# Attention and expert convolutions on eight cores: the group matrix made on chip, the last image's mixing begun by ScalarE, and all orders of work arranged anew

## The edit

The group matrix is no longer loaded: GpSimd fills it and cuts the blocks with two `affine_select`s. The load of the vectors waits for the first tile of x. The first weights are split into high and low parts for keys and for queries apart, keys first, and earlier on VectorE and ScalarE. For the last image ScalarE makes the first product of each of the two chains of experts (even and odd) for each layer, and VectorE goes on in steps of two experts instead of four. The tables are arranged anew.

```diff
-WARM = (13, 1, 6, 1, 0)
+WARM = (12, 2, 8, 1, 0)
...
-MERGE = ("pool", "pool", "pool", "dve", "dve", "pool", "dve", "none")
+MERGE = ("pool", "pool", "pool", "dve", "dve", "dve", "dve", "none")
...
-            for at in (0, C):
-                sp.dma_start(w_stage[:, :, at:at + P], wqkv[:, :, at:at + P]).then_inc(w_first_loaded, 16)
+            for at in (C, 0):
+                sp.dma_start(w_stage[:, :, at:at + P], wqkv[:, :, at:at + P]).then_inc(w_first_loaded[at], 16)
...
+            nc.gpsimd.memset(gavg[:, :], 1 / (GROUP * SUBSETS)).then_inc(gavg_set, 1)
+            for n, sign in enumerate((1, -1)):
+                pool.wait_ge(gavg_set, n + 1)
+                nc.gpsimd.affine_select(out=gavg[:, :], in_=gavg[:, :], pattern=[[-sign * GROUP, P // GROUP], [0, GROUP]], compare_op=ALU.is_ge, fill=0.0,
+                                        base=(GROUP - 1) * n, channel_multiplier=sign).then_inc(gavg_set, 1)
...
-            pe.wait_ge(gavg_loaded, 16)
+            pe.wait_ge(gavg_set, 3)
...
+            def begin_mix(part):
+
+                act.wait_ge(rw_chain, B)
+                for e in range(2):
+                    act.wait_ge(ex_loaded[e], 16)
+                    nc.scalar.activation(sums_of_last(part)[e], expert_part(part, e), ACT.Copy, scale=rw[:, e:e + 1]).then_inc(mix_begun, 1)
...
-            nc.scalar.dma_start(gavg[:, :], group_avg).then_inc(gavg_loaded, 16)
+            act.wait_ge(x_loaded[0][0], 16)
             nc.scalar.dma_start(vec[:, :], vecs).then_inc(norm_loaded, 16)
+            act.wait_ge(w_first_loaded[C], 16)
+            nc.scalar.activation(w_part(w_hi[:, :, :], W_KEYS), w_part(w_stage, W_KEYS), ACT.Copy).then_inc(w_hi_ready, 1)
             act.wait_ge(aff, 3)
             high_part(0, 0, x0_high)
-            act.wait_ge(w_first_loaded, 32)
-            nc.scalar.activation(w_part(w_hi[:, :, :], W_FIRST), w_part(w_stage, W_FIRST), ACT.Copy).then_inc(w_hi_ready, 1)
+            act.wait_ge(w_first_loaded[0], 16)
+            nc.scalar.activation(w_part(w_hi[:, :, :], W_QUERIES), w_part(w_stage, W_QUERIES), ACT.Copy).then_inc(w_hi_ready, 1)
...
             def mix_last(step):
 
-                i, (part, half) = B - 1, divmod(step, 2)
...
+                part, pair = divmod(step, E // 2 - 1)
+                sums = sums_of_last(part)
+                n = MIXED * part
+                if pair == 0:
+                    dve.wait_ge(mix_begun, 2 * part + 2)
...
-                for e in range(E // 2 * half, E // 2 * half + E // 2):
-                    if e < 2:
-                        nc.vector.tensor_scalar(sums[e], ex[e][:, c0:c1], rw[:, e:e + 1], None, ALU.mult).then_inc(tail_chain, 1)
-                    else:
...
+                for e in (2 * pair + 2, 2 * pair + 3):
+                    wait(dve, tail_chain, n + e - 3 if pair else 0)
+                    nc.vector.scalar_tensor_tensor(out=sums[e % 2], in0=expert_part(part, e), scalar=rw[:, e:e + 1], in1=sums[e % 2],
+                                                   op0=ALU.mult, op1=ALU.add).then_inc(tail_chain, 1)
...
             for c in range(CC):
                 stats(0, c)
+                if c == 1:
+                    dve.wait_ge(w_hi_ready, 1)
+                    first_low(W_KEYS)
                 job("gna", 0, c, place(("gna", 0, c)))
...
+                if c == 1:
+                    dve.wait_ge(w_hi_ready, 2)
+                    first_low(W_QUERIES)
                 job("gnb", 0, c, place(("gnb", 0, c)))
...
-            dve.wait_ge(w_hi_ready, 1)
-            nc.vector.tensor_tensor(w_part(w_lo[:, :, :], W_FIRST), w_part(w_stage, W_FIRST), w_part(w_hi[:, :, :].bitcast(F32), W_FIRST),
-                                    ALU.subtract).then_inc(dve_set, 1)
```

VectorE's order at the end, from `WORK` (mixl is one step of `mix_last`):

```diff
-     (0, "rlast", 1, 1), (0, "nlast", 1, 0), (0, "nlast", 1, 1), (0, "proj", 1, 0), (0, "gates", 1, 0), (0, "mixl", 1, 0), (0, "mixl", 1, 1),
-     (0, "plast", 1, 0), (0, "proj", 1, 1), (0, "plast", 1, 1), (0, "mixl", 1, 2), (0, "mixl", 1, 3), (0, "conv3", 0, 0), (0, "conv3", 0, 1),
-     (0, "conv3", 0, 2), (0, "conv3", 0, 3), (0, "mixl", 1, 4), (0, "mixl", 1, 5), (0, "conv3", 1, 0), (0, "conv3", 1, 1), (0, "conv3", 1, 2),
...
+     (0, "nlast", 1, 0), (0, "sumo", 1, 2), (0, "rlast", 1, 1), (0, "proj", 1, 0), (0, "nlast", 1, 1), (0, "gates", 1, 0), (0, "mixl", 1, 0),
+     (0, "mixl", 1, 1), (0, "mixl", 1, 2), (0, "plast", 1, 0), (0, "proj", 1, 1), (0, "plast", 1, 1), (0, "mixl", 1, 3), (0, "mixl", 1, 4),
+     (0, "mixl", 1, 5), (0, "mixl", 1, 6), (0, "conv3", 0, 0), (0, "conv3", 0, 1), (0, "conv3", 0, 2), (0, "conv3", 0, 3), (0, "mixl", 1, 7),
+     (0, "mixl", 1, 8), (0, "conv3", 1, 0), (0, "conv3", 1, 1), (0, "conv3", 1, 2), (0, "conv3", 1, 3), (0, "conv3", 1, 4), (0, "conv3", 1, 5),
```

More of the change, by code:

```diff
@@ L74 @@
 SCORE_PARTS = [(kt, part) for kt in range(KT) for part in range(4 if kt < WHOLE else 3)]
-LANES = ("SSSSFSSSSSFSFSSFSSFSSSSSSSSFSSFSSF", "FSFSSFSSSSSFSSSSSSFSFSSSFSSSFSSSSS")
+LANES = ("SSSSFSSSSFSSSFSSSSSSFSSSFFSSSSSFSF", "FSFSSSFSSSSFSSSSSFSFSSSSSFSSFSSSSS")
 FILLS = 2 * NH * QT
@@ L95 @@
     {0: [("pv", 0, 0), ("comp", 0, 0), ("gna", 1, 0)], 1: [("gnb", 1, 0), ("pv", 0, 1), ("z", 0, 0)], 2: [("pv", 0, 2), ("qk", 1, 0), ("v", 1, 0),
[2 rows of a table removed]
[L98 to L103, removed]
-)
@@ L108 @@
[L108 to L111, removed]
[2 rows of a table added]
+    {0: [("qk", 1, 5), ("proj", 0, 0), ("pv", 1, 0), ("proj", 0, 1), ("qk", 1, 6), ("proj", 0, 2), ("proj", 0, 3), ("z", 1, 0)], 1: [("router", 0, 0),
+     ("qk", 1, 7), ("pv", 1, 1), ("z", 1, 1)], 2: [("pv", 1, 2)], 3: [("z", 1, 2), ("conv1", 0, 0), ("pv", 1, 3), ("tap", 0, 0), ("proj", 1, 0),
+     ("router", 1, 0)], 4: [("last", 1, 0), ("logits", 1, 0), ("last", 1, 1), ("proj", 1, 1), ("tap", 0, 1), ("tap", 0, 2), ("tap", 0, 3),
+     ("tap", 0, 4), ("conv1", 1, 0), ("conv3", 0, 0), ("conv3", 0, 1), ("conv3", 0, 2), ("conv3", 0, 3), ("tap", 1, 0), ("tap", 1, 1), ("tap", 1, 2),
+     ("tap", 1, 3), ("tap", 1, 4), ("tap", 1, 5), ("tap", 1, 6), ("tap", 1, 7), ("tap", 1, 8), ("tap", 1, 9), ("conv3", 1, 0), ("conv3", 1, 1),
+     ("conv3", 1, 2), ("conv3", 1, 3), ("conv3", 1, 4), ("conv3", 1, 5), ("conv3", 1, 6), ("conv3", 1, 7)]},
+)
@@ L112 @@
+PROLOGUE = [("v", 0), ("fills", 0), ("fills", 1), ("v", 1), ("qk", 4), ("fills", 2), ("v", 2), ("fills", 3), ("fills", 4), ("qk", 5), ("fills", 5),
+            ("fills", 6), ("v", 3), ("v", 4), ("v", 5), ("qk", 6), ("fills", 7), ("v", 6), ("qk", 7), ("v", 7), ("bias", 0)]
+PROLOGUE_ACT = [("qk", 0), ("qk", 1), ("qk", 2), ("qk", 3), ("v", 0), ("v", 1), ("qk", 4), ("v", 2), ("qk", 5), ("v", 3), ("v", 4), ("v", 5), ("v", 6),
+            ("kd", 0), ("qk", 6), ("v", 7), ("kd", 2), ("qk", 7)]
 PROLOGUE_POOL = (0, 2)
-PROLOGUE_DVE = [("qk", 0), ("kd", 0), ("fills", 0), ("qk", 3), ("fills", 1), ("fills", 2), ("fills", 3), ("fills", 4), ("fills", 5), ("fills", 6),
-            ("fills", 7), ("bias", 0), ("kd", 2)]
@@ L116 @@
-WARM = (13, 1, 6, 1, 0)
-FIRST = [(term, 0, f) for term in range(2) for f in range(4)] + [(0, 1, 0), (0, 1, 1), (1, 1, 0), (1, 1, 1), (2, 0, 0), (2, 0, 1), (0, 1, 2), (0, 1, 3),
-         (1, 1, 2), (1, 1, 3), (2, 1, 0), (2, 1, 1), (2, 0, 2), (2, 0, 3), (2, 1, 2), (2, 1, 3)]
-WORK = (
[L125 to L135, removed]
-     (0, "rlast", 1, 1), (0, "nlast", 1, 0), (0, "nlast", 1, 1), (0, "proj", 1, 0), (0, "gates", 1, 0), (0, "mixl", 1, 0), (0, "mixl", 1, 1),
-     (0, "plast", 1, 0), (0, "proj", 1, 1), (0, "plast", 1, 1), (0, "mixl", 1, 2), (0, "mixl", 1, 3), (0, "conv3", 0, 0), (0, "conv3", 0, 1),
-     (0, "conv3", 0, 2), (0, "conv3", 0, 3), (0, "mixl", 1, 4), (0, "mixl", 1, 5), (0, "conv3", 1, 0), (0, "conv3", 1, 1), (0, "conv3", 1, 2),
-     (0, "conv3", 1, 3), (0, "conv3", 1, 4), (0, "conv3", 1, 5), (0, "conv3", 1, 6), (0, "conv3", 1, 7)]},
@@ new lines @@
+PROLOGUE_DVE = [("qk", 0), ("fills", 0), ("qk", 3), ("fills", 1), ("fills", 2), ("fills", 3), ("kd", 0), ("fills", 4), ("fills", 5), ("fills", 6),
+            ("fills", 7)]
+WARM = (12, 2, 8, 1, 0)
+FIRST = [(0, 0, 0), (1, 0, 0), (0, 0, 1), (0, 0, 2), (1, 0, 1), (1, 0, 2), (0, 0, 3), (1, 0, 3), (0, 1, 0), (0, 1, 1), (1, 1, 0), (1, 1, 1), (2, 0, 0), (2, 0, 1),
+         (0, 1, 2), (0, 1, 3), (1, 1, 2), (1, 1, 3), (2, 1, 0), (2, 1, 1), (2, 0, 2), (2, 0, 3), (2, 1, 2), (2, 1, 3)]
+WORK = (
+    {0: [(0, "kd", 0, 2), (0, "bias", 0, 0)], 1: [(0, "stats", 1, 0), (0, "qk", 0, 4), (0, "bnv", 0, 0), (0, "stats", 1, 1), (0, "qk", 0, 5),
+     (0, "kd", 0, 4), (0, "add", 0, 7), (0, "gna", 1, 0), (15, "gnb", 1, 0), (16, "add", 0, 11), (16, "add", 0, 12), (16, "kd", 0, 6)],
+     2: [(0, "add", 0, 13), (0, "add", 0, 14), (14, "recip", 0, 0), (16, "add", 0, 19), (16, "qk", 0, 7), (16, "add", 0, 20), (16, "add", 0, 21),
+     (16, "kd", 1, 0), (16, "qk", 1, 0), (16, "qk", 1, 1), (16, "qk", 1, 3)], 3: [(0, "kd", 1, 2), (16, "add", 0, 26), (16, "add", 0, 29)]},
```

(86 more changed lines are left out.)

19 lines of the change are left out of this document (9 added, 10 removed), and 14 rows, old and new, of tables (ACT_WORK, SIDE, WORK).

## What the kernel has to compute

```python
# layer 0: group norm, attention over 1024 pixels, 4 heads of 64, residual
xn = group_norm(x, gn_w, gn_b)                       # 32 groups of 8 channels
q, k, v = split(einsum('oc,bchw->bohw', qkv_w, xn) + qkv_b)
attn = softmax(einsum('bhdm,bhdn->bhmn', q, k) / 8, axis=-1)
x = x + proj_w @ einsum('bhmn,bhdn->bhdm', attn, v) + proj_b
# layer 1: three convolutions whose weights are mixed from 8 experts for each image
rw = sigmoid(mean(x, (2, 3)) @ router_w.T + router_b)
W1, W2, W3 = (einsum('be,eoihw->boihw', rw, w) for w in (w1, w2, w3))   # 1x1, 3x3, 1x1
out = relu(bn1(conv(x, W1)))      # 256 -> 64 channels
out = relu(bn2(conv(out, W2)))    # 64 -> 64
return relu(bn3(conv(out, W3)) + x)   # 64 -> 256
```

## Baseline

| | |
|---|---|
| time, median of 3 runs (lowest to highest) | 232.19 us (231.94 to 232.26) |
| the profiled execution's own time / its span | 231.03 us / 228.5 us |
| spans of the 8 cores | 226.1 to 228.5 us (slowest: core 6) |
| granted TensorE clock, means of the cores | 0.985 to 0.999 |
| busy in the span: TensorE, VectorE, ScalarE, GpSimd | 217.3, 191.6, 122.4, 101.0 us |
| HBM read, written | 8.22 MB, 2.13 MB |

### Its profile

How to read it: one execution, slowest core, us unless ns; L and a number is a source line. 1 busy time by engine, 2 the same in 40 slices (tenths; PEclk the granted TensorE clock), 3 DMA queues, 4 the chain that set the end, 5 groups by cost and what they waited for, 6 DMA issues and landing times.

```text
span 228.5 us, 3799 instructions; the slowest of 8 cores (226.1 to 228.5 us)
## 1 busy us (share of the span) xinstructions
PE 217.3 (95%) x1292; PEld 131.9 (58%) x1292; DVE 191.6 (84%) x340; ACT 122.4 (54%) x232; POOL 101.0 (44%) x82
## 2 busy tenths in 40 slices
...
GB/s 116 176 184 136 4 0 2 3 8 56 3 2 1 3 1 0 2 78 35 64 27 132 24 215 3 2 3 2 1 110 1 49 0 14 33 3 0 1 185 184
DMA packets 8979, 10.65 MB, mean 47 GB/s; under 512 B 2752, under 2 KB 5248, under 8 KB 8960
## 3 DMA queue, kind: packets, MB, share of 16 engines
...
q10 hardware_dynamic: 288, 0.08, 0.2%
...
HBM read 8.22 MB, written 2.13 MB: 45 GB/s over the span
## 4 chain that ended last, share of the span: by engine, by line
PE 87%; DVE 3%; DMA 3%; ACT 2%; issue 2%; POOL 2%; ACTq 0%; SPq 0%; DVEq 0%
PE S L1036 24%; PE R L808 10%; PE S L1015 10%; PE R L994 8%; PE S L1017 6%; PE S L1019 6%; PE R L889 4%; PE S L808 3%; DMA xin<-in_x_dram 3%; PE R L956 2%; PE S L1023 2%; PE R L882 2%; PE R L927 2%; PE S L1043 1%; PE R L878 1%
## 5 line engine op out<-in xcount | busy, mean ns | idle before, releaser
L1272 DVE TENSOR_REDUCE mx<-R 128x1 f32<-128x512 f32 x121 | 73.7, 680 | 4.3 <-PE R L994 4.0
L1115 ACT ACTIVATE prob<-S 128x512 f32<-128x512 f32 x128 | 66.0, 603 | 3.9 <-PE S L1023 3.2
L1036 PE MATMUL S<-prob,V 128*64 128x512 f32 x256 | 56.9, 595 | 0.0
L1017 PE MATMUL S<-q_hi,k_lo 64*128 64x512 f32 x128 | 45.9, 406 | 0.0
L994 PE MATMUL R<-k_hi,q_hi 64*128 64x512 f32 x121 | 41.6, 404 | 0.0
L1015 PE MATMUL S<-q_hi,kd_hi 64*128 64x512 f32 x96 | 39.8, 437 | 0.0
L1036 PEld LDWEIGHTS S<-prob,V 128*64 128x64 f32 x256 | 18.2, 137 | 34.4 <-issue 32.9
L1019 PE MATMUL S<-q_lo,kd_hi 64*128 64x512 f32 x96 | 32.6, 395 | 0.0
L433 DVE TENSOR_TENSOR psum_d<-psum_d,prob 128x1024 f32<-128x1024 f32 x20 | 30.2, 1512 | 0.5
L433 POOL TENSOR_TENSOR psum_p<-psum_p,prob 128x1024 f32<-128x1024 f32 x11 | 26.5, 2411 | 1.7 <-ACT prob L1115 1.2
L433 POOL TENSOR_TENSOR psum_p<-prob 128x1024 f32<-128x1024 f32 x8 | 19.1, 2389 | 15.0 <-ACT prob L1115 15.0
...
## 6 DMA issues: line engine op xcount, KB each, us to landing
...
```

Source lines behind the costliest of these rows:

```text
L1017: last = nc.tensor.matmul(s_bank(g, kt, a), k_lo[own(a), p, keys], q_hi[own(a), p, px(hf)], start=False, stop=False, skip_group_check=True)
L1036: last = nc.tensor.matmul(pv_bank(BLOCKS * i + b)[own(a), :], V[:, i, b // NH, kt, a * D:a * D + D], prob[:, s % PBUF, a, :], start=(kt == ...
L1115: nc.scalar.activation(prob[:, s % PBUF, a, :], s_bank(BLOCKS * i + s // KT, s % KT, a), ACT.Exp, scale=D ** -0.5).then_inc(exp_done, 1)
L1272: nc.vector.reduce_max(mx[:, g % 2, nh, QT * a + q:QT * a + q + 1], place(("fill", 0, number)), AX.X).then_inc(max_read, 1)
```

## Timing with the edit

Change in run time: -1.1%.

The changed kernel takes 229.28 us (median of 4 runs, 228.96 to 230.25), the kernel before 232.13 in the same comparison: a ratio of 0.9888 with a 95% interval of 0.9855 to 0.9921, so about 2.6 us less. The forecast was 230.8 us with a range of 229.6 to 232.1. Runs in which the cores of a die were far slower at a low clock (2 of 27 of the kernel before, 1 of 10 of the one with opening and end) are left out of all numbers here.

The account below looks back on a forecast made before the run. The prediction took TensorE as the bound from 26 to 200 us, leaving only the end and opening to shrink. It summed 232.2 - 1.5 (end) + 0.2 (middle), opening 0, to 230.9, and predicted 230.8 us, range 229.6 to 232.1.

Parts of the forecast that it names:

- 64 KB less ahead of x (perhaps 0.2 us): In the opening, 64 KB less to load before x was set against the longer warm-up, perhaps 0.2 us.
- I count 0 for the opening: In the opening, extra warm-up time was set against the smaller load, earlier key weights and the clock: 0 us net.
- chance that more work keeps the clock up: In the opening, more warm-up work might keep TensorE's clock up; no size was given.
- Eight warm-ups for six in the second gap, priced 0.4 to 0.85 us: Before the second channel block, eight warm-up pairs for six cost 0.4 us more at full clock, 0.85 at 0.58.
- The end, forecast at 1.5 us: After image 0's last eviction, third-layer mixing shrinks from 3.8 to about 2.0 us; the end gains about 1.5 us.
- The two parts that were read from VectorE: At the end, two multiplies go to ScalarE and experts 2 and 3 use VectorE's 1.05 us wait; weights ready near 219.1.
- the first four evictions of the result move 1.6 us ahead: At the end, the first four result evictions come 1.6 us earlier; the second four start near 221.8 instead of 223.3.
- The middle, forecast at +0.2 us: In the middle, waits opened by the new orders were expected to cost 0.2 us.
- TensorE is busy 173.4 of 174 us, so a new order there can gain almost nothing: From 26 to 200 us, TensorE was taken as full, so reordering could gain almost nothing and only open waits.

Follow-up runs that it names:

- the one with opening and end: Kernel before with matrix on chip, later vectors, split key/query weights, new warm-ups, ScalarE beginning expert chains, steps of two; old middle and prologue tables: 230.41 us, ratio 0.9928.
- the end alone: Kernel before with ScalarE beginning the chains of experts and VectorE mixing in steps of two, experts 2 and 3 before image 0's evictions: 231.34 us, ratio 0.9983.
- the opening alone: Kernel before with matrix on chip, later vectors, split key/query weights, new first-product order, warm-ups 12, 2, 8, 1, 0; old tables: 230.75 us, ratio 0.9956.

## Afterwards

### Why the prediction was right in direction and wrong in size

**The main cause.** The largest part, 0.9 to 1.2 of the 2.6 us, comes from a load of 64 KB that is no longer there. It stood at the head of ScalarE's DMA queue while SyncE's queue brought x. With it the second tile of x came to VectorE later than 6.9 us on 11 of the 32 cores traced, without it on none of 32. A late core pays twice. Its opening runs about 2.2 us later even at full clock, and TensorE stands idle for the first statistics (0.6 to 2.6 us). On some late cores TensorE's clock is then also at 1.2 GHz for 7 to 10 us, which costs about 2 us more. As the metric is the slowest of eight cores, nearly every run paid. Making the matrix on chip and nothing else took the slowest core from 229.7 to 228.5 us and the runs with a core below a mean clock of 0.98 from 23 of 25 to 0 of 6; putting the unused load back gave 9 of 10 and a ratio of 1.0004.

**"64 KB less ahead of x (perhaps 0.2 us)" and "I count 0 for the opening".** This step failed. The load was priced by its bytes on one core. Its price was the late arrival on an unlucky core, the idle TensorE behind it and at times the low clock: 1.2 us of the slowest core. The forecast named the low clock (0.58 on the profiled core) and a "chance that more work keeps the clock up", and then put nothing in the sum for it. The rows of all eight cores were at hand; they had four cores with full clock before 20 us and four without, and the two latest landings of x on the two slowest cores (228.3 and 228.5 us).

The Trainium skill, "DMA: Bandwidth & Descriptors", section "Queues, rings and completion order", says that each DMA engine takes packets in turn from the queues it has work for. The run with the unused load agrees as far as it goes: a load on another queue, awaited by nobody, made x late on the slowest core (7.97 us). That the turns are by packet no run here shows.

The Trainium skill, "TensorE: Matmul & The Clock Gate", section "What's actually happening", has the clock set by how busy the array has been recently, and its table gives two states, 1.2 and 2.4 GHz. The traces agree on the levels: pairs of matmuls of 128x512 in the opening took 1.05 us where the granted clock was 0.50 and 0.62 where it was 1.00. That more work keeps the clock up is borne out by the kernel before with 20 warm-ups instead of 13, which filled the idle time and had no core below 0.98 in 10 runs. But the length of the idle time did not decide it. Of the ten traced cores that idled over 1 us ahead of the first statistics, four were at half clock for 7 to 10 us, three for 3 to 4 us, and three (idle 1.13, 2.18 and 2.23 us) not at all. With the matrix on chip alone five of eight cores still had 3 to 4 us at half clock, with no such idle time. What decides between them stays open.

**Eight warm-ups for six in the second gap, priced 0.4 to 0.85 us.** The price held (16 matmuls in 2.03 us at full clock, 12 in 1.58), but nothing waited for them: on the profiled core they end at 8.9 us and the next statistics come at 10.0. But the opening as changed gave no more than the matrix alone (230.75 and 230.27 us). The vectors, issued only after the first tile of x, land at 9.86 us, and GpSimd waits 4.6 us for them. So the rest of the opening (vectors later, keys and queries split apart, more warm-ups) gives nothing that these runs can show.

**The end, forecast at 1.5 us.** The two parts that were read from VectorE held: the multiplies moved to ScalarE, the step of experts 2 and 3 filled the gap, and the weights were ready at 219.15 (forecast 219.1). That it came so close is luck: the core was 0.4 us earlier at image 0's evictions, and the mixing behind them took 2.5 us instead of 2.0, as its first multiply-add took 0.91 us. What failed was the step "the first four evictions of the result move 1.6 us ahead". TensorE's program has the taps of both halves before conv3, and the traces show it in that order; it did not start conv3 for the first half while the taps of the second still run to 220.1 us (in the kernel before to 220.5). So only the 0.52 us in which TensorE had waited for the mixed weights was there to be won. The stretch from image 0's first eviction to image 1's went from 7.36 to 6.80 us on every core, in the whole change as with the end alone.

**The middle, forecast at +0.2 us.** From the first probabilities x values to image 0's first conv3 eviction it gave 0.6 us back instead: 168.65 to 168.07 us in the median of the cores. The step that failed is "TensorE is busy 173.4 of 174 us, so a new order there can gain almost nothing". It takes the busy time as fixed. It was not: the same 998 matmuls were busy for 168.36 us before and 167.74 after (medians of the cores), while the idle time rose a little, from 0.27 to 0.39 us. Core 5 before, then after (window, length, PE busy, PEclk, DMA share, GB/s):

```profile
43.84:212.31 168.47, 168.33 (x998) 1.00 0.11 30
44.55:212.52 167.97, 167.60 (x998) 1.00 0.11 28
```

So the gain is in how the matmuls follow one another in the new order, and not in waits that closed. Which matmuls are shorter behind which others stays open. The old tables cost waits as well once the opening was new: TensorE then idled 0.78 us in this stretch in the median, and waited up to 1.6 us ahead of image 0's projection for GpSimd, which waited for the reciprocals from DRAM. The time agrees in size: the opening and the end with the old tables take 230.4 us, with the new ones 229.4. This part is read from traces and by subtraction; the tables alone were not measured.

By the ratios the whole change is worth 2.6 us (interval 1.8 to 3.4), and the opening and the end with the old tables 1.7 (1.0 to 2.4), which leaves 0.9 to the tables. Of the 1.7 us the traces give the end 0.55, which leaves 1.1 to the opening, where the opening alone measured 1.0. The forecast had 0 for the opening, 1.5 for the end and -0.2 for the tables: the first and the last were about 1 us too small each and the end about 1 us too large, so that the errors in part cancelled.
